# A gated attention and FFN layer in fp32: FFN weights summed on TensorE with a diagonal of gates, their rests taken by VectorE, and the orders of all engines at both ends rewritten

## Chip, cores, metric

One Trainium2 chip, one core of it. The metric is the device time of one execution in microseconds (us), the median of several runs. An execution is a little longer than the span of the profile, which goes from the first to the last instruction.

## What is computed

The input `x` is 8 batches of 256 rows of 1024 numbers, all in fp32. The reference, cut to what matters:

```python
x = x + tanh(g_xattn) * xattn(layernorm(x), ctx, ctx)      # 8 heads of 128 columns
x = x + tanh(g_ffn) * (layernorm(x) @ W.T + b + contrib)

# xattn, an autocorrelation, for each head and each of its 128 columns:
corr = ifft(fft(q) * conj(fft(k))).real        # over the 256 rows
w, idx = top_k(corr, 11);  w = softmax(w)
out = sum_i  w_i * v[min(idx_i + pos, 255)]

# contrib: 16 experts of rank 16, weighted with probs
contrib = einsum('bser,e,eor->bso', einsum('bsd,erd->bser', x, A), probs, B)
```

## The kernel before, in words

The Fourier transforms are products with small tables of cosines and sines (`tab`, `inv`, `vtab`). The 8 batches are cut into two halves of 512 columns each, which gives 16 units (u = 0 to 15), and into two sets of 128 rows each, which gives 16 row blocks (j = 0 to 15) for the FFN. A batch of the FFN can begin when both units of that batch are through the attention.

There is no planner. Each engine has functions for its pieces of work, and below them a list of calls written out by hand: that list is the order in which the engine works. An engine takes its instructions strictly in order, so a call that waits holds up everything behind it. The pieces of unit u are these.

- TensorE: `query_spectra` (L260, two fp32 products of 512 columns), `even_values` (L266, eight fp32r products of 512 columns) and `odd_values` (L284, six), `scores` (L297, eight small fp32 products), `turn_weights` (L307, four transposes for each of two halves), `even_weights` (L316) and `odd_weights` (L322), two fp32 products each, and `outputs` (L327, four fp32 products).
- ScalarE: copies out of PSUM (`copy_even_values`, `copy_odd_values`, `copy_scores`, `copy_weights`), `round_values` (fp32r parts of the values), `top_softmax` and `all_exps`, `normalize_queries`, and for each batch `row_sums` and `row_squares` (the statistics of the queries in `xq_sb`), `output_sums` and `output_squares`.
- VectorE: `score_products`, `score_sums`, `unfold_scores`, `first_tops`, `last_tops` and `choose` (the eleven largest), `even_products`, `odd_products`, `add_outputs`, and for the first units `fold_values`, `fold_queries` and `product_sums`.
- GpSimd: `fold_values`, `rest_of_values`, `fold_queries`, `fold_weights`, `product_sums`, `gated_bias` and small scales.

The FFN is one product of each row block with a weight matrix that holds everything: W, the sum of the experts, and the gate. It is prepared once, in 16 pieces of 128 rows by 512 columns, n = 0 to 15 (`prepare_weights(n)` on each engine). Before the change piece n goes through four engines:

1. TensorE multiplies `A` by the gated `B` (two fp32 products of 512 columns, L253) into bank n % 2 of `fo_ps`. From the third piece on it waits until VectorE has read piece n - 2 from that bank.
2. VectorE (L870) computes W times the gate plus the bank, into `W_sum`.
3. ScalarE (L507) rounds that to fp32r, `w_hi`.
4. GpSimd (L1218) subtracts, and `w_lo` is the rest. `w_lo` lies on the same bytes as `W_sum`.

The FFN of row block j is `normalize_rows(j)` on ScalarE, `turn_rows(j)` on TensorE (eight transposes, L339), `round_rows(j)` on ScalarE and `rest_of_rows(j)` on VectorE (the fp32r parts of the turned rows), then `ffn_rounded(j)` (32 fp32r products, L352) and `ffn_rest(j)` (16, L359) into `fo_ps`, and `add_ffn(j)` on VectorE, which ends in the store. `ffn_rounded(0)` waits for all 16 pieces of the weights. `A` is held in the rooms of `xhat` and `gbias`, the gated `B` in the room of the rows of batch 2. So these rooms come free only when the last product of the last piece has run:

```python
def after_weights(b):
    sp.wait_ge(prep_full, 2 * KD)
    first_rows(b)
    sp.dma_start(gbias[:, :], bias.partition_broadcast(P)).then_inc(ld_bias, 16)
...
def normalize_rows(j):
    act.wait_ge(ln2_step, LN_STEPS * (b + 1))
    if j == 0:
        scale_bias()                      # waits for ld_bias
        act.wait_ge(prep_full, 2 * KD)
```

All loads of any size and all stores are issued by SP, in a list of its own. `load_queries(b)` waits until ScalarE has normalized the queries of batch b - 1, `load_values(b)` until the values of batch b - 1 are folded, `store(j)` until `add_ffn(j)` is done; `store(j)` of the first five batches also waits for its own landing and then loads the rows of three batches later.

In this document "the start" is the stretch up to `ffn_rounded(0)`, "the middle" is from there to `even_weights(12)`, and "the end" is the rest.

## Time and profile before

| what | us |
|---|---|
| median of 3 runs (518.92 to 522.24) | 521.5 |
| the profiled execution, its own time | 522.07 |
| its span, first to last instruction | 520.3 |
| TensorE busy in the span | 484.6 |
| mean granted TensorE clock | 0.968 |

The profiled execution is 0.6 us above the median of the runs, and 1.8 us of its time lie outside the span. How to read the rows: a row of a timeline or of the chain of work has its start in us from the span's beginning, its length in us, the engine, and the line of the kernel. "x2" is two instructions: TensorE runs an fp32 product of 512 columns as two, an fp32r product as one. The length of a matmul includes its way through the array, so that matmuls that follow one another overlap; what a product costs in time is read from the chain, where the overlap is taken out.

### The profile page before, as it was taken

What the parts mean: (1) busy time and instruction counts of PE and PEld (TensorE: products, weight loads), DVE (VectorE), ACT (ScalarE), POOL (GpSimd) and SP (SyncE); (2) the same over time, 40 slices, a digit from 0 to 9 for tenths busy, and PEclk for the clock granted to TensorE, in tenths of its full rate; (3) what the DMA queues carried; (4) which work ended last, traced back from release to release, by engine and by line L of the source; (5) the groups of instructions that cost most, each with busy time, mean ns of one, the idle gap of its engine ahead of it and who ended that gap; (6) DMA issues with size and microseconds to landing.
All of it is one profiled execution on the core that took longest, in us unless ns stands there. A gap on an engine that the chain in (4) does not pass through costs nothing.

```text
span 520.3 us, 5956 instructions
## 1 busy us (share of the span) xinstructions
PE 484.6 (93%) x1914; PEld 325.0 (62%) x1914; DVE 388.6 (75%) x705; ACT 292.5 (56%) x592; POOL 312.7 (60%) x244
## 2 busy tenths in 40 slices
PE   8796976979799999999999999999999999999696
PEld 3453443444476767676777777767767677667574
DVE  1797699697889788887979796969797866748210
ACT  3449737576963885497639672966484525520200
POOL 1163848796989586858685968687867454120400
PEclk9999699899899999999999999999999999999699
DMA  7991023005300432043204320423020200100101
GB/s 255 407 414 66 0 81 122 0 1 203 122 0 1 162 122 81 0 159 125 82 1 140 144 82 1 150 79 135 1 81 1 81 10 32 42 27 14 42 40 41
DMA packets 11087, 46.13 MB, mean 89 GB/s; under 512 B 1712, under 2 KB 1712, under 8 KB 9136
## 3 DMA queue, kind: packets, MB, share of 16 engines
q1 hardware_dynamic: 10496, 45.75, 24.2%
q8 instruction: 15, 0.25, 0.2%
q14 instruction: 16, 0.13, 0.1%
q10 hardware_dynamic: 560, 0.00, 0.1%
HBM read 37.36 MB, written 8.39 MB: 88 GB/s over the span
## 4 chain that ended last, share of the span: by engine, by line
PE 73%; ACT 2%; POOL 2%; DVE 1%; DMA 1%; issue 1%; SPq 0%; POOLq 0%; DVEq 0%; ACTq 0%
PE fo_ps L352 24%; PE fo_ps L359 11%; PE vo_ps L331 4%; PE vo_ps L332 4%; PE tq_ps L264 4%; PE tq_ps L305 4%; PE tq_ps L339 3%; PE xw_ps L320 2%; PE xw_ps L319 2%; PE xw_ps L314 2%; PE xw_ps L324 2%; PE xw_ps L325 2%; DMA gbias<-in_b 1%; PE vo_ps L294 1%; PE vo_ps L293 1%
## 5 line engine op out<-in xcount | busy, mean ns | idle before, releaser
L352 PE MATMUL fo_ps<-w_hi,xT_r 128*128 128x512 f32 x256 | 83.4, 407 | 2.7 <-ACT xT_r L655 2.2
L352 PE MATMUL fo_ps<-w_lo_r,xT_r 128*128 128x512 f32 x256 | 81.6, 400 | 0.0
L1224 POOL TENSOR_TENSOR prob<-left 128x512 f32<-128x512 f32 x32 | 40.1, 1274 | 53.7 <-DVE left L920 53.7
L359 PE MATMUL fo_ps<-w_hi,xT_r 128*128 128x512 f32 x256 | 64.8, 405 | 0.0
L352 PEld LDWEIGHTS fo_ps<-w_hi,xT_r 128*128 128x128 f32 x256 | 48.7, 192 | 16.5 <-ACT xT_r L655 3.4
L352 PEld LDWEIGHTS fo_ps<-w_lo_r,xT_r 128*128 128x128 f32 x256 | 49.1, 192 | 12.1
L359 PEld LDWEIGHTS fo_ps<-w_hi,xT_r 128*128 128x128 f32 x256 | 47.3, 188 | 12.3 <-issue 1.9
L1207 POOL TENSOR_TENSOR KV_r<-KV,KV_r 128x1024 fp32r<-128x1024 f32 x15 | 35.8, 2388 | 30.6 <-ACT KV_r L572 30.6
L1230 POOL TENSOR_TENSOR WX<-WX 128x1024 f32<-128x1024 f32 x13 | 31.3, 2408 | 33.2 <-DVE WX L938 33.2
L624 ACT ACTIVATE WX<-xw_ps,pairs 128x1024 f32<-128x1024 f32 x16 | 17.8, 1113 | 42.3 <-PE xw_ps L314 42.3
L655 ACT ACTIVATE xT_r<-tq_ps 128x1024 fp32r<-128x1024 f32 x16 | 16.4, 1027 | 44.6 <-PE tq_ps L339 38.4
L331 PE MATMUL vo_ps<-WX,inv 128*128 128x512 f32 x64 | 33.9, 612 | 6.8 <-POOL WX L1231 4.1
L1213 POOL TENSOR_TENSOR xr<-xr,gbias 128x1024 f32<-128x1024 f32 x16 | 38.0, 2378 | 3.2 <-ACT xhat L648 3.2
L985 DVE TENSOR_TENSOR xr<-xr,fo_ps 128x1024 f32<-128x1024 f32 x16 | 19.4, 1213 | 24.8 <-PE fo_ps L359 24.8
L592 ACT ACTIVATE corr<-tq_ps 128x512 f32<-128x512 f32 x16 | 9.5, 595 | 48.5 <-PE tq_ps L305 48.5
L890 DVE TENSOR_TENSOR corr<-corr,tq_ps 128x512 f32<-128x512 f32 x16 | 11.0, 686 | 34.2 <-ACT corr L592 34.2
L929 DVE TENSOR_TENSOR WX<-xw_ps,V 128x1024 f32<-128x1024 f32 x16 | 19.6, 1224 | 20.3 <-PE xw_ps L320 10.4
L332 PE MATMUL vo_ps<-WX,inv 128*128 128x512 f32 x64 | 33.6, 607 | 0.0
L305 PEld LDWEIGHTS tq_ps<-inv,QX 128*128 128x128 f32 x256 | 30.8, 192 | 4.4 <-DVE QX L885 2.0
L305 PE MATMUL tq_ps<-inv,QX 128*128 128x128 f32 x256 | 31.4, 276 | 0.4 <-DVE QX L885 0.3
L1231 POOL TENSOR_TENSOR WX<-WX 128x1024 f32<-128x1024 f32 x13 | 31.8, 2443 | 0.0
L648 ACT ACTIVATE xhat<-xr,shift,rstd 128x1024 f32<-128x1024 f32 x16 | 19.7, 1234 | 18.5 <-POOL shift L1182 17.1
(134 smaller groups left out, 1199.8 us busy)
## 6 DMA issues: line engine op xcount, KB each, us to landing
vt<-in_ctx SPq DMA_DIRECT2D x8, 1024.0 KB, 6.8
xr<-in_x SPq DMA_DIRECT2D x16, 512.0 KB, 4.1
out<-xr SPq DMA_DIRECT2D x16, 512.0 KB, 2.9
xq_sb<-in_xq SPq DMA_DIRECT2D x7, 1024.0 KB, 6.2
vl<-in_v_last SPq DMA_DIRECT2D x8, 512.0 KB, 4.3
w_lo<-in_W SPq DMA_DIRECT2D x8, 512.0 KB, 15.7
xq_sb<-in_xq SPq DMA_DIRECT2D x2, 512.0 KB, 6.3
xr<-in_B SPq DMA_DIRECT2D x1, 1024.0 KB, 12.8
```

The lines of the kernel that those rows point to most:

```text
L264: mm(tq_ps[:, n, :], tab[:, c:c + P], src[:, :], start=True, stop=True).then_inc(q_full, 1)
L305: last = mm(tq_ps[:, n, cols], QX[:, plane, cols], inv[:, c:c + P], start=True, stop=True)
L331: mm(vo_ps[:, n, :], inv[:, c0:c0 + P], WX[:, p0, :], start=True, stop=False)
L332: last = mm(vo_ps[:, n, :], inv[:, c1:c1 + P], WX[:, p1, :], start=False, stop=True)
L352: mm(fo_ps[:, q, :], xT_hi[:, k, :], wt[:, k, q * HALF:(q + 1) * HALF], start=(k == 0 and wt is w_hi), stop=False)
L359: last = mm(fo_ps[:, q, :], xT_lo[:, k, :], w_hi[:, k, q * HALF:(q + 1) * HALF], start=False, stop=(k == KD - 1))
L648: nc.scalar.activation(xhat[:, :], x_tile(b, r), ACT.Identity, bias=shift[1][:, b, r:r + 1], scale=rstd[1][:, b, r:r + 1]).then_inc(xhat_d ...
L1207: ptt(KV_r[:, 0::2, :], KV[:, 0::2, :], KV_r[:, 1::2, :].bitcast(F32), ALU.subtract).then_inc(kv_lo, 1)
L1213: ptt(x_tile(j // 2, j % 2), x_tile(j // 2, j % 2), gbias[:, :], ALU.add).then_inc(gb_added, 1)
L1224: ptt(prob[:, :, f * P:(f + 1) * P], left[:, :, 0:P], left[:, :, P:L], op).then_inc(fold_step, 1)
L1230: ptt(WX[:, 0:4:2, :], WX[:, 0:4:2, :], WX[:, 1:4:2, :], ALU.add).then_inc(p2s_done, 1)
L1231: ptt(WX[:, 4:8:2, :], WX[:, 4:8:2, :], WX[:, 5:8:2, :], ALU.subtract).then_inc(p2s_done, 1)
```

## The change

The middle of the order lists, units 7 to 11, stays almost as it was. What is changed:

1. **Weights.** TensorE takes a third fp32 product into the same bank, `W` times a 128x128 diagonal of the gate, `gates`. It waits for the bank until VectorE has taken the rest of piece n - 2. ScalarE rounds straight from PSUM. VectorE subtracts from PSUM. GpSimd has no part in it.
2. **SP's loads.** Queries of batch 1 come before the last four pieces of W, values of batch 1 before the rows of batches 0 and 1, and the rows of batch 2 with the bias after the queries and values of batch 3. Two stores change places with loads of queries.
3. **Orders at the start,** on all four engines. On TensorE the pieces of the weights stand later and further apart; the last of them is now just before `even_values(5)` and `turn_rows(0)`.
4. **Orders at the end.** On TensorE `outputs(15)` stands ahead of `ffn_rounded(13)`, where it stood between `ffn_rounded(13)` and `ffn_rest(13)`.

```diff
+        gates = xT_room[:, 1, 0, :]
 (SP)
-            for k in range(2, KD):
-                sp.dma_start(W_sum[:, k, :], W[k * P:(k + 1) * P]).then_inc(ld_W[k], 16)
+            for k in range(2, 4):
+                sp.dma_start(W_in[:, k, :], W[k * P:(k + 1) * P]).then_inc(ld_W[k], 16)
+            load_queries(1)
+            for k in range(4, KD):
+                sp.dma_start(W_in[:, k, :], W[k * P:(k + 1) * P]).then_inc(ld_W[k], 16)
+            load_values(1)
             first_rows(0)
             first_rows(1)
-            load_queries(1)
-            load_values(1)
             load_queries(2)
             load_values(2)
-            after_weights(2)
             load_queries(3)
             load_values(3)
+            after_weights(2)
+            load_queries(4)
             store(0)
-            load_queries(4)
             load_values(4)
...
             store(5)
+            store(6)
             load_queries(7)
-            store(6)
 (TensorE, piece n of the weights)
                 if n == 0:
                     pe.wait_ge(ld_A, 32)
-                    pe.wait_ge(pB_done, 2)
+                    pe.wait_ge(pB_done, 3)
+                cols = slice(q * HALF, (q + 1) * HALF)
                 if n >= 2:
-                    pe.wait_ge(prep_sum, n - 1)
+                    pe.wait_ge(prep_lo, n - 1)
                 for a in range(2):
-                    last = mm(fo_ps[:, q, :], A_sb[a][:, kd * P:(kd + 1) * P], pB[:, a, q * HALF:(q + 1) * HALF],
-                              start=(a == 0), stop=(a == 1))
-                last.then_inc(prep_full, 1)
+                    mm(fo_ps[:, q, :], A_sb[a][:, kd * P:(kd + 1) * P], pB[:, a, cols], start=(a == 0), stop=False)
+                pe.wait_ge(ld_W[kd], 16)
+                mm(fo_ps[:, q, :], gates, W_in[:, kd, cols], start=False, stop=True).then_inc(prep_full, 1)
 (TensorE, order at the start)
             turn_weights(3, p2o_done, 6)
+            scores(4, qp_done, 10)
             even_weights(3, wf_done, 4)
+            prepare_weights(15)
+            even_values(5, x1_step, 9)
             turn_rows(0, corr_done, 10)
-            even_values(5, x1_step, 9)
+            odd_values(5, ve_evac, 6)
             odd_weights(3, p2e_done, 8)
             query_spectra(5, ft_lo, 1)
-            odd_values(5, ve_evac, 6)
             ffn_rounded(0)
 (TensorE, order at the end)
+            ffn_rounded(12)
+            odd_weights(15, p2e_done, 32)
             turn_rows(13, ft_lo, 13)
-            even_weights(15, wf_done, 16)
             ffn_rest(12)
-            odd_weights(15, p2e_done, 32)
+            outputs(15, x1_step, 45)
             ffn_rounded(13)
-            outputs(15, x1_step, 45)
             ffn_rest(13)
             turn_rows(14, ft_lo, 14)
 (ScalarE)
-                act.wait_ge(prep_sum, n + 1)
-                nc.scalar.activation(w_hi[:, kd, cols], W_sum[:, kd, cols], ACT.Copy).then_inc(prep_hi, 1)
+                act.wait_ge(prep_full, n + 1)
+                nc.scalar.activation(w_hi[:, kd, cols], fo_ps[:, n % 2, :], ACT.Copy).then_inc(prep_hi, 1)
...
             copy_even_values(1)
-            row_sums(1)
-            row_squares(1)
             top_softmax(0)
+            copy_odd_values(1)
+            double_last(1)
             all_exps(0)
+            prepare_weights(3)
+            copy_scores(1)
+            row_squares(1)
...
+            constant_term(3)
+            normalize_rows(0)
+            copy_even_values(5)
+            prepare_weights(15)
             round_rows(0)
 (VectorE)
+                dve.wait_ge(ld_tab, 16)
+                tt(gates, ident, g_t[:, 1:2].broadcast_to((P, P)), ALU.mult).then_inc(pB_done, 1)
...
-                dve.wait_ge(ld_W[kd], 16)
-                dve.wait_ge(prep_full, n + 1)
-                stt(out=W_sum[:, kd, cols], in0=W_sum[:, kd, cols], scalar=g_t[:, 1:2], in1=fo_ps[:, n % 2, :],
-                    op0=ALU.mult, op1=ALU.add).then_inc(prep_sum, 1)
+                dve.wait_ge(prep_hi, n + 1)
+                tt(w_lo[:, kd, cols], fo_ps[:, n % 2, :], w_hi[:, kd, cols].bitcast(F32), ALU.subtract
+                   ).then_inc(prep_lo, 1)
 (GpSimd)
-            def prepare_weights(n):
-                kd, cols = n // 2, slice(n % 2 * HALF, (n % 2 + 1) * HALF)
-                pool.wait_ge(prep_hi, n + 1)
-                ptt(w_lo[:, kd, cols], W_sum[:, kd, cols], w_hi[:, kd, cols].bitcast(F32), ALU.subtract
-                    ).then_inc(prep_lo, 1)
```

## Rows read from the trace of the kernel before

**Rows 1.** The page, busy time of each engine and its share of the span.

```profile
PE 484.6 (93%) x1914; PEld 325.0 (62%) x1914; DVE 388.6 (75%) x705; ACT 292.5 (56%) x592; POOL 312.7 (60%) x244
```

**Rows 2.** Stretches: length, busy time of PE, PEld, DVE, ACT, POOL, granted clock, DMA.

```profile
17.75:145.44 127.69, 107.53 (x349) 59.44 (x349) 105.89 (x205) 84.34 (x180) 86.82 (x72) 0.92 0.34 129
145.44:376.22 230.78, 230.45 (x994) 163.84 (x993) 194.22 (x360) 150.61 (x305) 175.20 (x132) 1.00 0.24 83
376.22:515.60 139.38, 133.02 (x549) 96.03 (x547) 81.62 (x131) 49.44 (x99) 47.71 (x33) 0.96 0.09 35
46.90:61.20 14.30, 9.27 (x20) 4.45 (x19) 10.60 (x24) 9.89 (x16) 11.32 (x9) 0.64 0.00 1
```

**Rows 3.** TensorE's waits: us in total, times, longest.

```profile
PE xw_ps L319 <- ACT WX L624: 6.3, 6, 2.8
PE vo_ps L331 <- POOL WX L1231: 4.1, 1, 4.1
PE xw_ps L314 <- POOL prob L1224: 3.8, 1, 3.8
```

**Rows 4.** Chain of work, pieces of the start and the middle: start, length, what.

```profile
145.60 7.47 PE fo_ps L352 x32
153.07 1.78 PE tq_ps L305 x16
154.85 0.86 PE vo_ps L331 x2
...
191.73 0.87 PE tq_ps L339 x8
```

**Rows 5.** Groups by line: shapes, count, busy us, mean ns, idle before.

```profile
L1218 POOL TENSOR_TENSOR w_lo_r<-w_lo,w_hi 128x512 fp32r<-128x512 f32 x16 | 20.2, 1273 | 0.0
L884 DVE TENSOR_TENSOR QX<-QX 128x512 f32<-128x512 f32 x16 | 19.1, 1195 | 0.5
L870 DVE SCALAR_TENSOR_TENSOR w_lo<-w_lo,pairs,fo_ps 128x512 f32<-128x512 f32 x16 | 11.8, 738 | 0.2 <-PE fo_ps L253 0.2
L955 DVE TENSOR_TENSOR xr<-xr,vo_ps 128x512 f32<-128x512 f32 x16 | 11.0, 688 | 0.5
L507 ACT ACTIVATE w_hi<-w_lo 128x512 fp32r<-128x512 f32 x16 | 9.8, 618 | 3.7 <-DVE w_lo L870 3.7
L592 ACT ACTIVATE corr<-tq_ps 128x512 f32<-128x512 f32 x16 | 9.5, 595 | 48.5 <-PE tq_ps L305 48.5
```

**Rows 6.** Timelines of single engines in the start: start, length, engine, line.

```profile
17.75 1.10 PE L264 MATMUL tq_ps<-eq,tab 128*128 128x512 f32 x2 [2.81 <-DVE oq L1025]
...
38.66 1.06 ACT L528 ACTIVATE scrap<-xq_sb 128x1024 bf16<-128x1024 f32 x1 [1.95 <-DMA xq_sb<-in_xq]
...
43.45 0.19 ACT L598 ACTIVATE heads<-top 128x4 f32<-128x4 f32 x1
...
51.76 1.97 PE L314 MATMUL xw_ps<-tab,prob 128*128 128x128 f32 x8 [3.83 <-POOL prob L1224]
...
119.69 1.02 PE L253 MATMUL fo_ps<-xr,gbias 128*128 128x512 f32 x2
...
121.58 0.43 SPq L186 DMA_DIRECT2D gbias<-in_b  x1
...
128.38 1.15 ACT L634 ACTIVATE gbias<-gbias,pairs 128x1024 f32<-128x1024 f32 x1 [3.02 <-DMA gbias<-in_b]
129.44 1.23 ACT L648 ACTIVATE xhat<-xr,shift,rstd 128x1024 f32<-128x1024 f32 x1
```

**Rows 7.** Chain of work, from the last `outputs` on.

```profile
477.87 1.23 DVE xr L953
...
484.77 1.98 PE tq_ps L339 x8
486.78 1.03 ACT xT_r L655
487.85 10.44 PE fo_ps L352 x32
```

More of the change, by code:

```diff
@@ L397, in _ @@
-            even_values(3, x1_step, 6)
-            query_spectra(3, corr_done, 6)
+            prepare_weights(8)
+            query_spectra(3, corr_done, 6)
+            prepare_weights(9)
+            outputs(1, vo_evac, 3)
+            prepare_weights(10)
+            even_values(3, x1_step, 6)
+            prepare_weights(11)
             turn_weights(2, p2o_done, 4)
             odd_values(3, ve_evac, 4)
+            scores(3, qp_done, 8)
             even_weights(2, wf_done, 3)
-            scores(3, qp_done, 8)
+            prepare_weights(12)
@@ L403, in _ @@
+            query_spectra(4, corr_done, 8)
             odd_weights(2, p2e_done, 6)
             even_values(4, vo_evac, 4)
+            prepare_weights(13)
+            odd_values(4, ve_evac, 5)
             prepare_weights(14)
+            outputs(2, vo_evac, 5)
+            turn_weights(3, p2o_done, 6)
+            scores(4, qp_done, 10)
+            even_weights(3, wf_done, 4)
             prepare_weights(15)
-            query_spectra(4, corr_done, 8)
-            odd_values(4, ve_evac, 5)
@@ L433, in _ @@
             ffn_rest(1)
-            for k in range(5, 11):
+            for k in range(5, 12):
                 even_weights(k, wf_done, k + 1)
@@ L445, in _ @@
                 ffn_rest(k - 3)
-            even_weights(11, wf_done, 12)
-            turn_rows(8, corr_done, 26)
-            even_values(13, x1_step, 33)
-            odd_weights(11, p2e_done, 24)
-            query_spectra(13, ft_lo, 9)
-            ffn_rounded(8)
-            odd_values(13, ve_evac, 14)
-            scores(13, qp_done, 28)
-            outputs(11, vo_evac, 14)
-            turn_weights(12, p2o_done, 24)
-            ffn_rest(8)
             even_weights(12, wf_done, 13)
@@ L701, in _ @@
             all_exps(1)
+            normalize_queries(3)
+            constant_term(0)
+            prepare_weights(5)
             copy_even_values(2)
-            normalize_queries(3)
+            row_sums(2)
             copy_weights(1)
+            prepare_weights(6)
+            row_squares(2)
             copy_scores(2)
             constant_term(1)
+            prepare_weights(7)
             copy_odd_values(2)
+            round_values(3)
+            prepare_weights(8)
+            normalize_queries(4)
@@ L755, in _ @@
             copy_even_values(6)
-            top_softmax(5)
-            output_sums(1)
-            normalize_queries(7)
-            for k in range(5, 10):
+            all_exps(5)
+            copy_odd_values(6)
+            row_sums(4)
+            output_squares(1)
+            row_squares(4)
+            copy_scores(6)
+            round_values(7)
+            copy_weights(5)
+            normalize_rows(2)
+            round_rows(2)
+            top_softmax(6)
+            constant_term(5)
@@ new lines, in _ @@
+            copy_even_values(7)
+            copy_odd_values(7)
+            normalize_rows(3)
+            normalize_queries(8)
+            double_last(4)
+            all_exps(6)
+            copy_scores(7)
+            normalize_queries(9)
+            copy_weights(6)
+            round_values(8)
+            round_rows(3)
+            top_softmax(7)
+            constant_term(6)
+            copy_even_values(8)
+            output_sums(2)
+            output_squares(2)
+            copy_odd_values(8)
@@ L760, in _ @@
+            all_exps(7)
+            copy_scores(8)
+            row_sums(5)
+            normalize_rows(4)
+            copy_weights(7)
+            round_values(9)
+            row_squares(5)
+            round_rows(4)
+            constant_term(7)
+            copy_even_values(9)
+            normalize_queries(10)
+            copy_odd_values(9)
+            top_softmax(8)
+            double_last(5)
+            for k in range(8, 12):
                 all_exps(k)
-                copy_odd_values(k + 1)
@@ L768, in _ @@
                 round_values(k + 2)
-                normalize_rows(k - 3)
-                if k % 2 == 1:
+                if k % 2 == 0:
+                    top_softmax(k + 1)
+                else:
                     row_squares((k + 3) // 2)
```

408 lines of the change are left out of this document (203 added, 205 removed).

## The prediction

> **What bounds the kernel now.** I read the page first, then the busy time in stretches, TensorE's waits, the chain of work and the timelines. The page has TensorE busy for 93% of the span and nothing else above 75% [rows 1]. The stretches say where the missing 7% lies: in the middle TensorE is busy for 230.45 of 230.78 us at full clock, in the start it is busy for 107.53 of 127.69 us at a mean clock of 0.92, and in the end for 133.02 of 139.38 us at 0.96 [rows 2]. So the middle is bound by TensorE's own work, and only the start and the end can be shortened by another order. The waits name who was late: copied weights from ScalarE, sums from GpSimd and folded weights from GpSimd [rows 3].
>
> A busy engine at half clock hides idle time, so I count work at full clock instead. From the chain, an fp32 product of 512 columns costs 0.86 us, an fp32r product 7.47 / 32 = 0.233, a `scores` 1.78, a turn of eight transposes 0.87 [rows 4]. The start holds 72 fp32 products (12 in `query_spectra`, 32 in the weights, 16 in `even_weights` and `odd_weights`, 12 in `outputs`), 84 fp32r products, 5 `scores` and 5 turns: 61.9 + 19.6 + 8.9 + 4.4 = 94.8 us of work in a stretch of 127.7 us. 32.9 us are lost to idling and low clock.
>
> **Part 1, the weights.** TensorE gets 16 more fp32 products: 16 x 0.86 = 13.8 us. They are full fp32, since both `gates` and `W_in` are. The start then holds 108.6 us of work. The trace shows no product with a diagonal; the bounds are those of its neighbours, 0.233 (fp32r) and 0.86 (fp32), so 3.7 to 13.8 us, and I take the upper end because the types are those of the 0.86 row. ScalarE's rounding reads PSUM instead of SBUF: 595 instead of 618 ns by a copy of the same size [rows 5], no change. VectorE exchanges the sum of 738 ns for a difference with one operand in PSUM, 688 ns by its like [rows 5]: 16 x 0.05 = 0.8 us less. Making `gates` is one instruction on a quarter of the columns, between 0 and 0.69 us, I take 0.2, and it lies in front of a piece that stands behind two other calls. GpSimd loses 16 x 1.273 = 20.2 us, in a stretch in which it was busy for 86.8 us [rows 2, 5].
>
> The wait is new in kind. Before, the bank of `fo_ps` came free after one VectorE instruction; now it needs a turn of ScalarE and one of VectorE, 0.6 + 0.7 us, and whatever stands ahead of these in two lists. What is queued behind a TensorE that waits there is the attention of units 1 to 5. I followed the new lists by hand from call to call with the durations of the trace: pieces 2 to 15 find their bank free, by 1 to 7 us, since there is always other work between piece n - 2 and piece n. Bounds: 0 and 14 x 1.3 = 18 us. I take 0 here and keep 18 for the rivals.
>
> VectorE has an instruction with two operands in SBUF (L884) that takes 1195 ns, where one of the same size with one operand in PSUM takes 688 [rows 5]; it runs while GpSimd is busy. The Trainium skill (SBUF — State Buffer, on engine ports and contention) says that a VectorE instruction with two SBUF inputs and a GpSimd instruction that reads SBUF exclude each other for the whole instruction, and that one with a single SBUF input does not contend. By that rule the 16 GpSimd differences that go free VectorE as well as GpSimd; the row agrees as far as it goes. Its gain would be at most the excess in the start, 5 x 0.5 = 2.5 us, and it speaks for the rival that loses nothing at the start.
>
> **Part 2, the loads.** Queries of batch 1 landed at 38.66, which is when ScalarE's `row_sums(1)` could begin; it had idled for 1.95 us, and `row_sums(1)` and `row_squares(1)` then held up `top_softmax(0)` until 43.45 [rows 6]. Now the load stands ahead of four pieces of W and four row blocks (4 MB), and the squares stand behind the exponentials. SP blocks on it until `normalize_queries(1)` is done, about 22 us, and the last pieces of W follow a few us late; the first use of them is about 70 us. So `top_softmax(0)` starts about 8 us earlier, and with it everything that hangs on it: `choose(0)`, the folding on GpSimd, which also has no differences in its way any more, and `turn_weights(0)`, for which TensorE had idled 3.83 us until 51.76 and after which it ran at a mean clock of 0.64 [rows 2, 6]. By the lists `turn_weights(0)` is ready at about 45.4. The same kind of gain comes at `outputs(1)`, where the 4.1 us for GpSimd's sums go [rows 3], since the sum is not behind differences. In the same way `load_queries(7)` behind `store(6)` has several us to spare.
>
> **Part 3, the start in sum.** By the walk TensorE's first real work begins at 17.4 (before 17.75 [rows 6]), and the last piece of the weights ends at about E = 122.1; before it ended at 119.69 + 0.86 = 120.55 [rows 6]. What stood behind it then now stands before it, except `even_values(5)`, `turn_rows(0)`, `odd_values(5)`, `odd_weights(3)` and `query_spectra(5)`, 7.6 us together.
>
> Here the change costs something. `gbias` can be loaded only after the last piece. Before: end of the piece 120.55, load issued 121.58, landed and scaled from 128.38, rows normalized from 129.44 to 130.6 [rows 6], 10.1 us after E. TensorE had 12 us of other work for that time. Now it has only `even_values(5)`, 1.9 us (it waits for GpSimd until 0.9 us after E), so that it idles for about 7.3 us, and everything behind `turn_rows(0)` follows one by one: `ffn_rounded(0)` at E + 15.9 = 138.0. After a gap of this kind the clock was at its lower level for several us: the end shows a turn of 1.98 instead of 0.87 and 32 products in 10.44 instead of 7.47 us [rows 4, 7], 4.1 us lost. I add 4, and 3 us for what the walk leaves out, handing over between engines, port conflicts like that of L884, loads that compete. `ffn_rounded(0)` starts at 145.0, against 145.44: the start gains 0.4 us. Bounds: 138.0 (no clock loss, nothing left out), and 138.0 + 4 + 8 = 150 if the small losses are a quarter of the 32.9 of before. The value is low in confidence: three terms of 13.8, 11 and about -25 cancel.
>
> **Part 4, the middle.** The work is the same and TensorE's order too. ScalarE's `top_softmax` moves, in every second unit behind `copy_odd_values`, which delays `choose` by about 1.5 us where some 3 are free. 0; bounds -0.3 (all that is idle [rows 2]) and +3.
>
> **Part 5, the end.** Before, `outputs(15)` ends at 477.87, then VectorE's additions, the statistics, GpSimd and the normalization lead to `turn_rows(14)` at 484.77, 6.9 us later, and TensorE has only `ffn_rest(13)`, 3.73 us, to do [rows 7]. Now it has `ffn_rounded(13)` and `ffn_rest(13)`, 11.2 us, against a chain that gets about 1.2 us longer at most, since `rest_of_rows(13)` now stands in it. So the idle time of 3.2 us goes and the clock does not fall: 1.1 + 3.0 us [rows 4, 7]. That is 7.3; `ffn_rounded(13)` needs `add_ffn(12)`, which is done under `outputs(15)`. What is late next is the 1.1 us between turn and product, ScalarE's rounding, at each of the last two blocks, as before. Further up I find 0.5 us saved. In sum -7.8; bounds -9 and -4 (a wait for VectorE's sums in front of `outputs(15)`, two calls of 2.4 us each under 4.6 us of cover).
>
> **Sum.** -0.4 + 0 - 7.8 = -8.2 us. 522.07 - 8.2 = 513.9 for an execution like the profiled one; the median of the runs lies 0.6 lower, 513.3. I give 513. This measurement tells a change from none at about 1%, 5.2 us, so below 516.3 is faster and above 526.7 slower.
>
> **Rivals.**
> - *The start hides all of it.* The clock comes back during waits that are there anyway, and the port conflicts shrink as the skill's rule has it. `ffn_rounded(0)` at 139: -6.4 - 7.8, time 507. For it: the walk has TensorE idle for only 4 us before E. Against: before, the same lists on the same engines lost 32.9.
> - *The load of the bias costs more.* It queues behind the values of batch 3 and the rows of batch 2, and small stalls before E are at their upper bound: `ffn_rounded(0)` at 150, +4.6 - 7.8, time 518 to 519, within 1%. For it: the load now has 2.5 MB around it. Against: it took 6.8 us from issue to use with 2 MB around it [rows 6].
> - *The bank turn binds.* Place: the wait for `prep_lo` in pieces 2 to 15. Price: up to 14 x 1.3 = 18 us, with the attention waiting behind, so `ffn_rounded(0)` at 145 + 18 and the time 513 + 18 = 531, slower. It decides from about 0.95 us on average in each (13.4 us in all). For it: ScalarE and VectorE reach their part of a piece only when the calls ahead are done. Against: the distance between pieces n - 2 and n in TensorE's list.
> - *The end does not do what it should:* `outputs(15)` waits as long for sums as it saves. The time is 519.
>
> **Chances.** Forecast 0.50; start hides all 0.17; bias load or small losses 0.20; bank turn 0.08; end 0.05. Faster: 0.50 x 0.95 + 0.17 + about 0.08 of the third and fourth together = 0.72; same 0.20; slower 0.08. The range: low end 506 (second case), high end 520 (third and fourth), which leaves out the bank turn and some tails.
>
> **What would show it.** Right: TensorE's new product at 0.86 us each, 16 of them; a gap of 6 to 8 us before `turn_rows(0)`, ended by ScalarE's normalized rows, with a lower clock behind it; the gaps for folded weights and GpSimd's sums before it gone; `ffn_rounded(0)` near 145; no wait at `turn_rows(14)` and full clock from there; the middle still 231 us. Wrong: waits of TensorE for `w_lo`; a middle over 233 us; an idle stretch before `outputs(15)`; products with the diagonal at another price.

## The result and the profile after

| what | before | after |
|---|---|---|
| median of 18 runs each, us | 519.96 (518.92 to 522.24) | 517.60 (516.29 to 519.0) |
| the profiled execution, its own time | 522.07 | 517.64 |
| its span | 520.3 | 515.8 |
| TensorE busy | 484.6 | 488.4 |
| mean granted TensorE clock | 0.968 | 0.989 |

The ratio is 0.995, interval 0.994 to 0.996: half a per cent faster, within the 1% that counts as no change. The profiled executions differ by 4.4 us, the medians by 2.4, because the one of before lies 2.1 us above the median of its 18 runs; the three runs known then had put it at 0.6. The page of the kernel after:

```profile
PE 488.4 (95%) x1946; PEld 326.5 (63%) x1946; DVE 405.2 (79%) x706; ACT 293.0 (57%) x592; POOL 304.6 (59%) x228
```

32 more TensorE instructions and 16 fewer on GpSimd, as in the diff. VectorE grew by 16.6 us [rows 1] with one instruction more; some of its groups say why (groups by line: busy us, mean ns, idle before), the first five of after, the last of before:

```profile
L929 DVE SCALAR_TENSOR_TENSOR left<-left,prob 128x1024 f32<-128x1024 f32 x16 | 28.1, 1755 | 1.4 <-ACT prob L608 1.1
...
L894 DVE TENSOR_TENSOR QX<-QX 128x512 f32<-128x512 f32 x16 | 21.9, 1366 | 0.0
...
L879 DVE TENSOR_TENSOR w_lo_r<-fo_ps,w_hi 128x512 fp32r<-128x512 f32 x16 | 10.6, 680 | 0.0
...
L500 ACT ACTIVATE w_hi<-fo_ps 128x512 fp32r<-128x512 f32 x16 | 9.2, 583 | 4.4 <-PE fo_ps L259 4.3
L893 DVE TENSOR_TENSOR QX<-QX 128x512 f32<-128x512 f32 x16 | 19.1, 1191 | 0.4
```

```profile
L885 DVE TENSOR_TENSOR QX<-QX 128x512 f32<-128x512 f32 x16 | 14.2, 886 | 0.0
```

The new difference takes 680 ns and the rounding from PSUM 583, as forecast. But L929, part of `choose`, now takes 1755 ns where its twin of before (L920) took 1214, 8.7 us more in all, and L894 takes 1366 ns where its twin L885 took 886, 7.7 us more. Both have two operands in SBUF; so has L893, which stayed as it was. The work of the weights became cheaper on VectorE, two of the old instructions dearer.

The stretches, in the columns of [rows 2]: the start, the middle, the end, and a piece of the start.

```profile
17.44:145.06 127.62, 113.36 (x380) 63.19 (x381) 104.76 (x202) 81.49 (x166) 72.40 (x59) 0.96 0.34 131
145.06:377.94 232.88, 231.82 (x995) 163.97 (x994) 209.54 (x364) 155.77 (x326) 179.75 (x129) 1.00 0.23 82
377.94:511.10 133.16, 129.49 (x549) 93.47 (x547) 83.55 (x130) 47.48 (x92) 49.43 (x33) 1.00 0.09 36
128.80:146.00 17.20, 9.07 (x26) 5.99 (x26) 5.78 (x11) 5.64 (x6) 8.18 (x9) 0.70 0.26 101
```

`ffn_rounded(0)` begins at 145.06 instead of 145.44. The middle is 232.9 instead of 230.8 us. From `even_weights(12)` to TensorE's last product it is 133.2 us, before 139.3 (376.22 to 515.50). So -0.4 + 2.1 - 6.1 = -4.4 us. The 0.4 us are a matter of where the first record of `ffn_rounded(0)` begins: in the chain of work, with the overlap taken out, it begins at 145.62 us, and before at 145.60 [rows 4]. By the chain the start gives nothing and the middle loses 1.7 us. TensorE's waits, in the form of [rows 3]:

```profile
PE tq_ps L343 <- ACT xhat L639: 8.1, 1, 8.1
PE vo_ps L277 <- DVE KV_r L1027: 2.4, 1, 2.4
PE fo_ps L356 <- ACT xT_r L646: 2.2, 2, 1.1
PE xw_ps L323 <- ACT WX L615: 1.9, 3, 1.2
PE xw_ps L318 <- POOL prob L1260: 1.7, 2, 1.0
...
PE vo_ps L335 <- POOL WX L1267: 0.6, 1, 0.6
```

The three waits of [rows 3] shrank from 14.2 to 4.2 us together, and one of 8.1 us took their place. The chain of work shows it:

```profile
123.75 1.72 PE fo_ps L257 x4
125.46 0.87 PE fo_ps L259 x2
...
126.35 0.33 SPq L173
...
127.20 7.53 DMA gbias<-in_b
...
135.87 1.23 ACT xhat L639
...
137.15 1.97 PE tq_ps L343 x8
...
472.11 0.86 PE vo_ps L336 x2
472.97 7.47 PE fo_ps L356 x32
480.44 3.73 PE fo_ps L363 x16
484.17 0.89 PE tq_ps L343 x8
485.07 1.03 ACT xT_r L646
...
486.15 7.74 PE fo_ps L356 x32
```

The last piece of the weights (L257 and the new L259) ends at 126.2 (126.3 in the chain); only then can the bias be loaded, its landing and the normalization end at 137.1, and the turn behind them takes 1.97 us, where the same turn without a gap takes 0.89. At the end `outputs(15)` is followed by 11.2 us of FFN, and the turn of block 14 waits for nothing. The 32 products behind it cost 7.74 us where they cost 10.44. So the stall of [rows 7] is gone, which stands among the waits of before as

```profile
PE tq_ps L339 <- ACT xhat L648: 3.2, 1, 3.2
```

### The profile page after: what moved, and what is told of

It reads as the page before. It is cut to its first block, busy times and chain, and to the rows that moved or that the text cites. A ratio compares the mean times of both kernels' runs of the same rounds, so it can differ in the third digit from the quotient of the medians.

```text
span 515.8 us, 5989 instructions
## 1 busy us (share of the span) xinstructions
PE 488.4 (95%) x1946; PEld 326.5 (63%) x1946; DVE 405.2 (79%) x706; ACT 293.0 (57%) x592; POOL 304.6 (59%) x228
## 4 chain that ended last, share of the span: by engine, by line
PE 71%; POOL 10%; DVE 8%; issue 4%; DMA 4%; ACT 2%; SPq 1%; POOLq 0%; DVEq 0%; ACTq 0%
PE fo_ps L356 20%; PE fo_ps L363 9%; PE tq_ps L309 5%; PE vo_ps L335 4%; PE vo_ps L336 4%; PE tq_ps L268 4%; PE fo_ps L257 3%; PE xw_ps L318 3%; PE xw_ps L323 2%; PE xw_ps L328 2%; POOL prob L1260 2%; DMA prob<-in_value_table 2%; PE xw_ps L329 2%; POOL WX L1267 2%; PE xw_ps L324 2%
## 5 line engine op out<-in xcount | busy, mean ns | idle before, releaser
L356 PE MATMUL fo_ps<-w_hi,xT_r 128*128 128x512 f32 x256 | 82.7, 404 | 2.2 <-ACT xT_r L646 2.2
L356 PE MATMUL fo_ps<-w_lo_r,xT_r 128*128 128x512 f32 x256 | 80.4, 395 | 0.0
L363 PE MATMUL fo_ps<-w_hi,xT_r 128*128 128x512 f32 x256 | 63.9, 401 | 0.0
L356 PEld LDWEIGHTS fo_ps<-w_lo_r,xT_r 128*128 128x128 f32 x256 | 48.0, 188 | 11.7
L994 DVE TENSOR_TENSOR xr<-xr,fo_ps 128x1024 f32<-128x1024 f32 x16 | 19.4, 1214 | 28.3 <-PE fo_ps L363 28.3
L335 PE MATMUL vo_ps<-WX,inv 128*128 128x512 f32 x64 | 33.0, 597 | 1.0 <-POOL WX L1267 0.6
L336 PE MATMUL vo_ps<-WX,inv 128*128 128x512 f32 x64 | 32.7, 592 | 0.0
L938 DVE TENSOR_TENSOR WX<-xw_ps,V 128x1024 f32<-128x1024 f32 x16 | 19.6, 1224 | 14.2 <-issue 7.9
L929 DVE SCALAR_TENSOR_TENSOR left<-left,prob 128x1024 f32<-128x1024 f32 x16 | 28.1, 1755 | 1.4 <-ACT prob L608 1.1
L1230 POOL TENSOR_TENSOR eq<-qh 128x512 f32<-128x512 f32 x15 | 21.5, 1435 | 11.2 <-ACT qh L558 7.4
```

Source lines behind the costliest of these rows:

```text
L335: mm(vo_ps[:, n, :], inv[:, c0:c0 + P], WX[:, p0, :], start=True, stop=False)
L336: last = mm(vo_ps[:, n, :], inv[:, c1:c1 + P], WX[:, p1, :], start=False, stop=True)
L356: mm(fo_ps[:, q, :], xT_hi[:, k, :], wt[:, k, q * HALF:(q + 1) * HALF], start=(k == 0 and wt is w_hi), stop=False)
L363: last = mm(fo_ps[:, q, :], xT_lo[:, k, :], w_hi[:, k, q * HALF:(q + 1) * HALF], start=False, stop=(k == KD - 1))
L929: stt(out=left[:, :, :], in0=left[:, :, :], scalar=0.95 * GONE, in1=prob[:, :, :], op0=ALU.is_le, op1=ALU.mult).then_inc(fold_step, 1)
L1230: ptt(eq[:, :], qh[:, 0, :], qh[:, 1, :], ALU.add).then_inc(q_fold, 1)
```

## The experiments

Each ran beside the kernel before on the same chip; "gain" and "against before" mean medians there (519.57 to 520.07 for before); "below after" compares with the 517.6 us of the result, which was measured elsewhere. E is the end of the last piece of the weights, F the begin of `ffn_rounded(0)`, both from the profile: after, E 126.2 and F 145.1; before, 120.6 and 145.4. They come from one execution each and vary by 1.0 to 1.4 us where nothing in front of them was changed: end_alone, with the start of before, has E 119.2 and F 144.2; bias_early, bias_mid and bias_mid_gb, with one start, have E 126.2, 127.3 and 126.2. My theory was that the start breaks even because the late E eats what loads and orders give, that the end gives 6 us and that the middle is unchanged. The rivals: a bank turn, an engine that binds the start, an end that gives less.

**1. bias_early: the gap at the bias alone.** `A`'s second half goes into the room of `xT_hi`, free until block 0, so that the bias can be loaded right behind the rows of batches 0 and 1 and not after the last piece.

```diff
-        A_sb = [xhat, gbias]
+        A_sb = [xhat, xT_room[:, 0, :, :].rearrange("p k n -> p (k n)")]
...
             first_rows(1)
+            sp.dma_start(gbias[:, :], bias.partition_broadcast(P)).then_inc(ld_bias, 16)
```

> The changed kernel, with the second half of A held in the room of the turned rows (xT_hi) instead of gbias, so that the bias is loaded behind the rows of batch 1 and nothing waits for it later. First theory: the 8.1 us before turn_rows(0) and the low clock behind them are the price of the late last piece of the weights. Then turn_rows(0) follows even_values(5), ffn_rounded(0) starts at 134 to 137 instead of 145, and the time is 8 to 11 us below that of the changed kernel, 507 to 510. Rival: another wait stands right behind it (constant_term(3) and the products that it needs, or the rest of the rows), and the gain is under 3 us.

Measured: 509.57 us, 0.981 (0.978 to 0.983) against before, 8.0 us below after. E stays and F falls to 135.2. The start, and ScalarE's timeline behind E:

```profile
17.49:135.22 117.73, 110.99 (x380) 61.24 (x381) 104.74 (x202) 81.21 (x166) 70.89 (x58) 1.00 0.37 142
```

```profile
127.41 1.14 ACT L625 ACTIVATE gbias<-gbias,pairs 128x1024 f32<-128x1024 f32 x1
128.46 1.22 ACT L639 ACTIVATE xhat<-xr,shift,rstd 128x1024 f32<-128x1024 f32 x1
```

As expected, scaling and normalization now follow E without a wait for the load, and TensorE waits 0.6 us before the turn. The clock of the start is 1.00 instead of 0.96. The gap costs 8 us in the time, 9.8 at F.

**2. before_bias_early: the same edit in the kernel before,** to see whether the gap was there too.

> The kernel before, with the second half of A in the room of the turned rows and the bias loaded behind the rows of batch 1. Nothing else. First theory: there ScalarE waited 3.0 us for the bias and TensorE 2.8 us behind it, with a low clock after it, so 2 to 5 us come back: 515 to 518. Rival: other calls of ScalarE and GpSimd bind that stretch as well, and less than 1 us comes back.

Measured: 520.94 us, 1.002 (1.001 to 1.004). Nothing is won, as its rival said: ScalarE's wait of 3.02 us for the bias [rows 6] goes, and its next call waits 2.95 us for TensorE's scores instead; TensorE's own wait of 2.8 us behind it stays. Something is lost (E and F come 1.0 us later), and ScalarE's timeline shows it:

```profile
39.88 1.06 ACT L528 ACTIVATE scrap<-xq_sb 128x1024 bf16<-128x1024 f32 x1 [3.06 <-DMA xq_sb<-in_xq]
```

Queries of batch 1 landed 1.2 us later than in [rows 6], behind the bias.

**3. loads_old: the kernel after with queries and values of batch 1 at their old place,** behind all of W and the rows of batches 0 and 1. The rest of SP's new order stays.

```diff
-            load_queries(1)
...
-            load_values(1)
             first_rows(0)
             first_rows(1)
+            load_queries(1)
+            load_values(1)
```

> The changed kernel with SP's old order at the start: all of W and the rows of batches 0 and 1 ahead of the queries and values of batch 1. Theory: row_sums(1) on ScalarE, with piece 2 and the even values of unit 1 behind it, waits for a load that lands at about 38.6 instead of 30, and fold_values(2) for values at 43 instead of 38; the last piece ends 4 to 8 us later and ffn_rounded(0) too, time 521 to 525. Rival: there is slack, under 1.5 us.

Measured: 524.32 us, 1.007 (1.005 to 1.010), 6.7 us above after; E 132.9, F 152.0. ScalarE in this kernel:

```profile
38.72 1.06 ACT L517 ACTIVATE scrap<-xq_sb 128x1024 bf16<-128x1024 f32 x1 [7.53 <-DMA xq_sb<-in_xq]
```

As expected. The place of these two calls (three loads) is worth more than the whole change: without it, the changed kernel is slower than the one before.

**4. end_alone: the kernel before with the new lists** of all four engines from `even_weights(12)` on; on TensorE:

```diff
             ffn_rest(12)
+            outputs(15, x1_step, 45)
             ffn_rounded(13)
-            outputs(15, x1_step, 45)
             ffn_rest(13)
```

> The kernel before, with the orders of all four engines from even_weights(12) on taken from the changed kernel; start, loads and the way of the weights are those of before. First theory: the 4.4 us between the two profiled executions are 6.1 us won in the end, 1.7 us lost in the middle and nothing at the start. Then this kernel has ffn_rounded(0) at 145 as before, a middle of 230.8 us, no wait at turn_rows(14), and is 5.5 to 7 us below the kernel before, so FASTER than the changed kernel by about 2. Rival: the start does win and the end is worth only the 2.4 us that separate the medians; then it is 2 to 3 us below before.

Measured: 518.52 us, 0.997 (0.995 to 0.998): 1.6 us, less than either expectation; 3.9 in the profiled executions, of which 1.2 stand at F, in a start that is not changed. The end itself is as in after, with 32 products in 7.73 us and no wait at `turn_rows(14)`. But where the old lists meet the new, two waits appear (TensorE from 355 us on):

```profile
PE vo_ps L273 <- POOL KV_r L1218: 1.7, 1, 1.7
PE xw_ps L314 <- POOL prob L1235: 1.4, 1, 1.4
```

So the splice costs about 3 us and the result is a lower bound; 1.6 + 3.1 = 4.7 us is an estimate of the end alone, if both waits count in full. The low clock that the new end avoids also isn't the same in every execution. The turn and the 32 products behind the stall took 1.98 + 10.44 us in the profile of before, 1.22 + 10.15 in that of before_pool_light and 1.11 + 9.22 in that of before_bias_early, whose ends are the same. The gain of the end lies between 1.6 and 6.1 us.

**5. no_third: the diagonal's product left out.** `last` is the second product with `A`; the wait for W stays. The FFN's weights then lack W.

```diff
-                pe.wait_ge(ld_W[kd], 16)
-                mm(fo_ps[:, q, :], gates, W_in[:, kd, cols], start=False, stop=True).then_inc(prep_full, 1)
+                last.then_inc(prep_full, 1)
```

> The changed kernel without the product of the diagonal with W, so that W is left out of the FFN's weights; all waits and orders stay, the one for W too. It takes 16 x 0.86 = 13.8 us of TensorE's work away. First theory: TensorE is now the bound of the start, so most of it comes back: the last piece ends 8 to 13 us earlier than 126, and the time is 8 to 13 us below the changed kernel. Rival: VectorE's and ScalarE's lists bind the start and the product is hidden; then the last piece moves by less than 4 us.

Measured: 516.93 us, 0.7 below after; E 124.7, F 143.3. Against before it is 0.995 (0.992 to 0.997), the ratio of after itself, so that in the medians no gain is clear of noise. 13.8 us of TensorE's work go and at most 1.8 us come back at F. TensorE's waits up to E sum to 19.0 us, 7.9 in after. The lines that grew, over the whole execution (0.6, 1.0, 1.7 and 1.2 us in after):

```profile
PE vo_ps L336 <- POOL WX L1268: 4.1, 2, 2.3
PE vo_ps L278 <- POOL KV_r L1250: 3.8, 4, 1.5
PE xw_ps L319 <- POOL prob L1261: 3.7, 3, 1.8
PE tq_ps L310 <- DVE QX L895: 3.3, 3, 2.0
```

The product ran in time that is idle without it. The rival was right that the last piece would move by less than 4 us; that VectorE's and ScalarE's lists bind was tested next.

**6. rest_eighth and light_both: VectorE's difference on 64 of 512 columns,** with the third product and without. The FFN multiplies by the rounded weights twice, so that their low part is left out.

```diff
-                tt(w_lo[:, kd, cols], fo_ps[:, n % 2, :], w_hi[:, kd, cols].bitcast(F32), ALU.subtract
+                tt(w_lo[:, kd, cols][:, 0:64], fo_ps[:, n % 2, 0:64], w_hi[:, kd, cols][:, 0:64].bitcast(F32), ALU.subtract
```

> The changed kernel with VectorE's differences cut from 512 to 64 columns, about 0.6 us less in each of 16; the FFN multiplies by the rounded weights twice instead of by their rest, so that the low part of the weights is left out and TensorE's work is the same. First theory, formed on the run without the third product: at the start a ring of VectorE, ScalarE and GpSimd is as long as TensorE's work, and TensorE's work of 101 us in 108.7 is now the lower bound; then lightening VectorE alone also gives little, the last piece ends 1 to 4 us before 126. Rival: VectorE alone binds, and the last piece ends 7 to 10 us earlier.

> The changed kernel with both reductions at once: no product of the diagonal with W (TensorE 13.8 us less) and VectorE's differences on 64 of 512 columns (about 9.6 us less); left out are W and the low part of the weights. Each alone moved the last piece by 1.5 us or less. First theory: TensorE's work and VectorE's list are two bounds of nearly the same length, each of which hides the other's relief; then both together bring the last piece forward by 4 to 9 us, to 117 to 122, and the time to 508 to 513. Rival: neither binds, but the order in which the engines hand over (softmax, choice, folding on GpSimd, turned weights); then the last piece stays above 123 and the time above 514.

Measured: 516.94 and 516.99 us, 0.994 (0.991 to 0.996) and 0.995 (0.993 to 0.998) against before, E 127.3 and 126.1. Both first theories failed, and the rival of light_both held. The sixteen differences take 3.2 us where they took 10.6, so that 7.4 us less on VectorE change nothing (9.6 were expected to go), and nothing together with TensorE's 13.8. So it was neither VectorE's part of the bank turn nor these differences in VectorE's list.

**7. before_pool_light: GpSimd's difference on 64 columns in the kernel before,** the part of the change that frees GpSimd. The low part of the weights is left out here too.

> The kernel before with GpSimd's differences on 64 of 512 columns, about 17 us less on GpSimd in the start; the FFN uses the rounded weights twice, so the low part of the weights is left out. It asks what taking the differences from GpSimd is worth in the old order. First theory: GpSimd's sums and values that TensorE waited for (4.1 and 2.2 us) come earlier, and 2 to 6 us come back, time 514 to 518. Rival: other lists bind there too, as with the bias, and it is within 1 us of before.

Measured: 519.87 against 519.57 us, ratio 1.0005 (0.999 to 1.002). As the rival said. The waits of 4.1 and 3.8 us for GpSimd [rows 3] are 4.1 and 4.3 us now. Both hang on what GpSimd waits for itself: it idles 4.3 us for VectorE ahead of the folded weights (4.0 in before) and 1.6 ahead of the sums (0.6 in before), so that the time it won turned into waiting.

**8. links_short, links_short_no_third, all_three: GpSimd's links in the hand-overs shortened** (folding of weights on 16 of 128 lags for units 0 to 3, sums of products on 64 of 512 columns for units 1 and 2; the rest of them is left out), then without the third product, then with experiment 6 too.

```diff
+                n = 16 if u < 4 else P
-                    ptt(prob[:, :, f * P:(f + 1) * P], left[:, :, 0:P], left[:, :, P:L], op)
+                    ptt(prob[:, :, f * P:f * P + n], left[:, :, 0:n], left[:, :, P:P + n], op)
```

> The changed kernel with GpSimd's fold_weights of units 0 to 3 on 16 of 128 lags and its product_sums of units 1 and 2 on 64 of 512 columns; the rest of these foldings and sums is left out. It shortens links of the chain from unit to unit (choice, folding, turning; products, sums, outputs) by about 4 x 2.1 + 2 x 4.1 = 16.6 us. Theory formed on the last runs, in which relieving TensorE, VectorE or GpSimd of weights work moved nothing: the start is set by this chain of hand-overs, with TensorE's work of 101 us close beneath it. Then the last piece ends 5 to 7.5 us earlier, at 118.5 to 121, where TensorE's work is the floor, and the time is 510 to 513. Rival: the chain is only one of many, and it moves by less than 2 us.

> The same without the product of the diagonal with W, which takes 13.8 us of TensorE's work out. Theory: with the links short TensorE's work binds, so that now taking the product away does show, unlike in no_third: the last piece ends 4 to 9 us before that of links_short, at 110 to 116, time 502 to 508. Rival: under 2 us, as with the long links.

> The changed kernel with all three reliefs: no product of the diagonal with W, VectorE's differences on 64 of 512 columns, GpSimd's foldings and sums of the first units on an eighth; left out are W, the low part of the weights and the rest of those foldings and sums. Theory: the start has three limits of nearly one length (TensorE's work, VectorE's list, the hand-over through GpSimd), so that each relief alone and each pair moved the last piece by at most 2.5 us; with all three gone it ends 7 to 12 us before that of the changed kernel, at 114 to 119. Rival: something else is a fourth limit (the loads, ScalarE's list), and it stays above 121.

| kernel | left out | median | E | F |
|---|---|---|---|---|
| after | nothing | 517.6 | 126.2 | 145.1 |
| no_third | 13.8 us of TensorE | 516.9 | 124.7 | 143.3 |
| light_both | the same, 7.4 us of VectorE | 517.0 | 126.1 | 144.5 |
| links_short | GpSimd's links | 514.4 | 123.9 | 140.2 |
| links_short_no_third | the same, 13.8 us of TensorE | 513.7 | 123.6 | 142.8 |
| all_three | all of these | 512.6 | 121.4 | 140.3 |

In both later runs the theory that the relief would now show failed: E was expected at 110 to 116 in links_short_no_third and at 114 to 119 in all_three. links_short itself fell short of its 118.5 to 121. The medians of the last three lie within each other's intervals (0.989, 0.988 and 0.986 against before, each by 0.003 or 0.004 up and down), so the 0.7 and 1.1 us between them show nothing. The stretch up to E of all_three, and TensorE's longest waits in it:

```profile
17.70:122.00 104.30, 91.50 (x318) 50.88 (x317) 87.83 (x183) 74.68 (x158) 48.42 (x50) 0.98 0.36 135
```

```profile
PE tq_ps L310 <- DVE QX L895: 3.3, 3, 2.0
PE vo_ps L278 <- DVE KV_r L1028: 3.0, 1, 3.0
PE xw_ps L324 <- ACT WX L616: 2.8, 1, 2.8
```

No engine is busy for more than 88% of it, the waits name VectorE, ScalarE and, for 1.9 us, GpSimd, and E moved by 4.8 us for 13.8 + 7.4 us of work left out on TensorE and VectorE and more on GpSimd. By elimination, what sets E here is the hand-over from list to list; this is argued and not shown. The loads and ScalarE's list, the rival of this run, were not tested. Which link it is with all three light I did not find.

**9. old_path: the kernel after with the old path of the weights** (the sum on VectorE, no third product, the difference on GpSimd). GpSimd's sixteen differences stand in its list again, and VectorE's pieces 3, 6 and 15 one call earlier.

> The changed kernel's loads and orders with the weights' old way: two products on TensorE, sum on VectorE, rest on GpSimd. Sixteen differences of 1.27 us stand in GpSimd's list again, and three of VectorE's pieces (3, 6, 15) stand one call earlier, since ScalarE now waits for them. First theory: it saves TensorE 13.8 us and costs GpSimd 20.2 us, and GpSimd has them to spare; then the last piece ends 4 to 9 us before 126 and the time is 4 to 9 us below the changed kernel, which would say that the new orders win and the diagonal loses. Rival: GpSimd's differences hold up folds and sums again, the last piece ends no earlier than 125 and the time is at or above that of the changed kernel.

Measured: 551.17 us, 1.059 (1.056 to 1.062); E 162.3, F 178.3. The first theory failed; the rival had it at or above after, but gave no reason for 34 us. ScalarE's largest wait:

```profile
ACT w_hi L499 <- DVE w_lo L877: 58.8, 12, 7.6
```

The new lists put ScalarE's rounding where it needs only TensorE. With a VectorE step ahead of it, each rounding stalls ScalarE, and with it all copies. It says that lists and path belong together; it doesn't price the path, for which the lists would have to be written anew, and that wasn't tried.

**10. bias_mid and bias_mid_gb: the slips of the middle.** In bias_early, `top_softmax(6)` and `(7)` go behind `copy_even_values`, `normalize_queries(9)` goes back behind `copy_even_values(8)`, and GpSimd's `fold_queries(8)` to `(12)` go behind `rest_of_values`; then also `gated_bias(0)` behind `product_sums(3)`.

```diff
-            top_softmax(6)
...
+            top_softmax(6)
...
-            fold_queries(8)
...
+            fold_queries(8)
...
-            gated_bias(0)
...
+            gated_bias(0)
```

> As bias_early, and in the middle ScalarE's top_softmax(6) and top_softmax(7) stand behind the copy of the even values again, and GpSimd's fold_queries(8) to (12) behind rest_of_values again, as in the kernel before (normalize_queries(9) moves back with them). First theory: TensorE's groups slip by 0.36, 0.35, 0.31 and 0.66 us at four places of the middle because of these two moves; then the middle is 1.3 to 1.7 us shorter than in bias_early and the time 507.5 to 508.5. Rival: the slips come from VectorE's list, which stays; then the time is that of bias_early within 0.5.

> As bias_mid, with GpSimd's gated_bias(0) behind product_sums(3) instead of ahead of fold_values(6). In bias_mid ffn_rounded(0) and (1) are 28.5 us apart where 26.6 is TensorE's work; GpSimd's sums keep VectorE's score_sums(5) for 4.2 us and the choice of unit 4 comes late, while GpSimd then waits 4.2 us for it. Theory: GpSimd's sums end 2.4 us earlier, so the distance falls to 27.3 to 27.8 and the time by 0.5 to 1.2. Rival: VectorE's sums just meet GpSimd's later, and nothing changes.

Measured: 508.80 and 507.10 us, 0.978 (0.976 to 0.980) and 0.975 (0.973 to 0.978). bias_mid gained 0.8 us, half of what I expected and inside the noise of the medians; in the profiles `ffn_rounded(0)` to `(8)` is 1.0 us shorter. Of the 1.7 us that bias_mid_gb gained over it, 0.75 are the moved call's, as expected (`ffn_rounded(0)` and `(1)` are 27.8 us apart instead of 28.5); 1.0 stands already at E, ahead of that call, where bias_early and bias_mid_gb agree. bias_mid_gb is the fastest kernel of the study, 12.8 us below before and 10.5 below after, at a mean clock of 1.000 in three of its four executions.

VectorE and GpSimd in bias_mid:

```profile
139.91 4.17 DVE L893 TENSOR_TENSOR QX<-QX 128x512 f32<-128x512 f32 x1
144.00 0.68 DVE L894 TENSOR_TENSOR QX<-QX 128x512 f32<-128x512 f32 x1
```

```profile
138.77 2.39 POOL L1266 TENSOR_TENSOR WX<-WX 128x1024 f32<-128x1024 f32 x1
141.13 2.40 POOL L1267 TENSOR_TENSOR WX<-WX 128x1024 f32<-128x1024 f32 x1
```

The same sum takes 0.68 us alone and 4.17 us while GpSimd does two of its own: it ends 0.55 us after GpSimd's second, as if it had begun only then. In bias_mid_gb, where one GpSimd sum is left beside this pair, the second sum takes 2.89 and ends 0.54 us after GpSimd's, which itself takes 2.86 us instead of 2.40:

```profile
139.71 2.89 DVE L894 TENSOR_TENSOR QX<-QX 128x512 f32<-128x512 f32 x1
```

## Why the prediction was right and wrong

**The start, as a sum: right, in part by luck.** F was forecast at 145.0 and came at 145.06; the gap at `turn_rows(0)` at 7.3 us and came at 8.1; a low clock behind it was forecast and is there (0.70 in its stretch), for about 2 instead of 4 us. bias_early shows the price of that gap. E itself was forecast at 122.1 and came at 126.2: the 3 us I had added for small losses became 4. A clock loss 2 us too large made up for that and for the gap. And the 145.4 us of before that it was held against were late: end_alone and before_pool_light, with the old order, have F at 144.2 and 144.7.

**The step that failed in the start: the third product at full price.** Part 3 had 13.8, 11 and about -25 cancel. loads_old shows that the new place of the loads of batch 1 carries 6.7 us, and bias_early that the gap costs 8 to 10. But the 13.8 us of the third product are no term of the sum: with it gone, F comes 1.8 us earlier, the ratio against before is the same, and TensorE waits for 11.1 us more. The -25 are wrong with it: with 1.8 for the product and 9.8 for the gap, all gains together are about 12 us (an estimate that takes the terms to add up), of which the loads give 6.9 at F and the orders, which no run tests alone, about 5. I charged TensorE's work at full price in a stretch in which, by my own count, it lost a quarter of the time to idling and low clock; here a list that waits for hand-overs absorbed the work. The freed GpSimd was worth nothing in the old order (before_pool_light). The step that failed was to price the start by engine work plus losses at all. As its two errors cancel, it is not what put the forecast off.

**The end: right in kind, too large.** -7.8 forecast, -6.1 in the profile. The wait at `turn_rows(14)` went and the clock held, as the steps said, for 3.2 + 1.1 + 2.7 us of the 7.3 forecast; further up a wait of 0.5 us for `add_ffn` went too. Two small waits take some of it back, 0.4 us for VectorE's sums before `outputs(15)`, which the bounds had named, and 0.7 at `odd_weights`:

```profile
PE xw_ps L328 <- DVE WX L939: 0.7, 1, 0.7
PE vo_ps L335 <- DVE WX L954: 0.4, 1, 0.4
```

In the medians it is less still, about 4.7 by end_alone, since the profiled execution of before had the dearest end of three: turn and products took 12.4 us in it, 11.4 and 10.3 in the two others.

**The middle: wrong.** 0 forecast, +2.1 measured (+1.7 in the chain), inside the bounds of -0.3 to 3. The step that failed is Part 4's "some 3 are free": I had counted `top_softmax` against VectorE's `choose`, which has room. What is late is ScalarE's next call. Timeline of ScalarE and TensorE in after:

```profile
196.15 0.70 ACT L620 ACTIVATE WX<-V,pairs 1x512 f32<-1x512 f32 x1
196.96 1.02 ACT L571 ACTIVATE V<-vo_ps 128x1024 f32<-128x1024 f32 x1
```

```profile
196.99 1.02 PE L268 MATMUL tq_ps<-oq,tab 128*128 128x512 f32 x2
198.13 0.47 PE L296 MATMUL vo_ps<-KV_r,vtab_hi 128*128 128x512 f32 x1
```

`odd_values` would begin 0.86 us after 196.99 and begins at 198.13, when the copy of the even values has left the bank. Two such slips and two of 0.3 and 0.7 us behind GpSimd's `rest_of_values` make the 1.7 us of the chain. bias_mid, which moves those calls, got 1.0 back, that is the first three; the one of 0.7 stays, one block of the FFN earlier, with TensorE still waiting 0.4 us for `rest_of_values`.

**The baseline.** I took 0.6 us off for the median; the kernel after has its profiled execution on its median. So 513.3 + 0.6 + 0.1 (start) + 2.1 (middle) + 1.7 (end) = 517.8, against 517.6. No step failed alone. Of a gain of 8.2 us, 2.1 went in the middle and 1.7 at the end, which leaves 4.4 us and is already below the bound of 5.2; 2.1 more went to a base that was itself that much above its median, and 2.4 are left. The base is no cause of its own: the dear end above and the late F are where that execution of before lost it.

**The rivals.** The measured time lies nearest to the 518 to 519 of the dearer bias load, but by another way: F did not come at 150. The bank turn didn't bind (rest_eighth; in after no product waits for `w_lo`, and TensorE's weight loads wait 0.5 us for it in all). The start didn't hide all: its price was the gap. The load of the bias was not the dear one of its rival: from E to the turn it took 11.0 us where 10.1 were forecast. The Trainium skill (SBUF — State Buffer, sections SBUF: two separate sides and Who interferes with whom) says that a VectorE instruction with two SBUF inputs contends with a GpSimd instruction that reads SBUF, and that whichever gets the shared ports first holds them for the whole instruction. The 4.17 us above agree. What I drew from it did not come. In before only one of the 32 sums L884 and L885 stood beside one of the sixteen differences, so there was next to nothing to free. And in the new lists GpSimd's `fold_queries` (L1230 and L1231) stands beside L894 and L929 in five units of the middle, where before nothing stood beside their twins. VectorE and GpSimd of after:

```profile
204.21 1.78 DVE L894 TENSOR_TENSOR QX<-QX 128x512 f32<-128x512 f32 x1
```

```profile
203.69 1.75 POOL L1230 TENSOR_TENSOR eq<-qh 128x512 f32<-128x512 f32 x1
```

The sum of 0.68 us takes 1.78 there, and GpSimd's of 1.28 takes 1.75. That is where much of VectorE's growth comes from: in bias_mid, where `fold_queries(8)` to `(12)` stand back at their old place, VectorE is busy for 395.1 us instead of the 406.3 of bias_early. Whether it cost time is open, as bias_mid moved other calls too.

## What to carry to other kernels

In a stretch where in-order lists hand work from engine to engine, an engine's busy time need not be the price of its work: measure one load order, one room or one list at a time. Here a product of 13.8 us was nearly free, and the place of three loads was worth 7 us. When a piece is moved later to ease its own stretch, look for what is chained behind its end; here a second room for `A` and an early load of the bias gave three times what the whole change did. Where the forecast gain is about 1%, more runs of the kernel before are worth more than another term, since one profiled execution can lie 0.4% above the median.

## What the runs showed of the hardware

- A VectorE sum of 128x512 with both operands in SBUF took 0.68 us alone and 1.78, 2.89 and 4.17 us beside GpSimd's sums; in each of the three it ended 0.54 or 0.55 us after one of them. GpSimd's sums grew too, from 1.28 to 1.75 and from 2.40 to 2.86 us.
- After 8.1 us without work for TensorE, the stretch from 128.8 to 146.0 had a granted clock of 0.70, so that TensorE was for a part of it at its lower level of 1.2 GHz instead of 2.4: a turn took 1.97 us, and the fp32r products behind it stood 0.43 us apart instead of 0.23. In bias_early, with waits of 0.6 us in the same place, the start ran at 1.00 and the turn took 1.09.
- One load of 0.5 MB issued ahead moved the landing of the queries behind it by 1.2 us (before_bias_early).
- The same instructions behind the same idle stretch, a turn and 32 products, took 12.4, 11.4 and 10.3 us in three profiled executions (before, before_pool_light, before_bias_early).
